# All ten low parts of a job on VectorE instead of seven on GpSimd and three on VectorE

### What does this kernel compute?

```python
x = x + attention(layernorm(x))
x = x + ffn(layernorm(x))
x = x + scan(layernorm(x))     # state = tanh(state * exp(A) + Bu_t), 512 steps
x = x + ffn(layernorm(x))

def ffn(xf):
    tw, ti = top_k(softmax(xf @ router_w + router_b), 8)   # of 64 experts
    tw = tw / sum(tw)
    routed = sum_e cw[e][:, None] * (silu(xf @ w1[e] + b1[e]) @ w2[e] + b2[e])
    shared = sum_i silu(xf @ sw1[i] + sb1[i]) @ sw2[i] + sb2[i]
    return routed + shared
```

### What does the change do?

The seven low parts of a job that GpSimd made one slot behind ScalarE's high part's place in the order (lag 2) are made by VectorE, at the place where it made the other three (lag 3). TensorE waits on one semaphore in place of two. GpSimd keeps the input's high part, the gates' parts and the layernorm's power.

```diff
-LO_POOL = (1, 5, 7, 10, 12, 15, 17)
-LO_DVE = tuple(j for j in SPLIT if j not in LO_POOL)
...
         @block.gpsimd
...
-            def low_part(s):
-                for q, j in behind(s, HI_LAG):
-                    if j in LO_POOL:
-                        n = q * NH + j
-                        pool.wait_ge(hi_ready, nth(SPLIT, q, j))
-                        nc.gpsimd.tensor_tensor(hid_lo[:, n % NPB], hid[:, n % NSB], hid_hi[:, n % NPB].bitcast(F32),
-                                                ALU.subtract).then_inc(lo_pool, 1)
-
-            slots(None, None, low_part, stages)
+            slots(None, None, None, stages)
...
         @block.vector
...
             def low_part(s):
                 for q, j in behind(s, LO_LAG):
-                    if j in LO_DVE:
+                    if j in SPLIT:
                         n = q * NH + j
                         dve.wait_ge(hi_ready, nth(SPLIT, q, j))
                         nc.vector.tensor_tensor(hid_lo[:, n % NPB], hid[:, n % NSB], hid_hi[:, n % NPB].bitcast(F32),
-                                                ALU.subtract).then_inc(lo_dve, 1)
+                                                ALU.subtract).then_inc(lo_ready, 1)
...
         @block.tensor
...
-                    if j in LO_POOL:
-                        pe.wait_ge(lo_pool, nth(LO_POOL, q, j))
-                    else:
-                        pe.wait_ge(lo_dve, nth(LO_DVE, q, j))
+                    pe.wait_ge(lo_ready, nth(SPLIT, q, j))
```

More of the change, by code:

```diff
@@ L297, in program @@
         hi_ready = sem("hi_ready")
-        lo_dve = sem("lo_dve")
-        lo_pool = sem("lo_pool")
+        lo_ready = sem("lo_ready")
         used = sem("used")
```

### What does the profiler show before the change?

The page is one execution under the profiler, slowest core; times in us unless marked ns, Lnnn a source line. Parts: engine busy times, 40 slices in busy tenths (PEclk is TensorE's granted clock), DMA queues, the critical chain, the costliest instruction groups (busy, mean ns, idle before and its releaser), DMA issues.

```text
span 754.1 us, 10170 instructions
## 1 busy us (share of the span) xinstructions
PE 691.9 (92%) x2792; PEld 450.3 (60%) x2792; DVE 554.7 (74%) x1755; ACT 459.0 (61%) x1209; POOL 254.0 (34%) x226
## 2 busy tenths in 40 slices
PE   2899999468999999999999999999999899999996
PEld 1444554245676566656566656666667576677664
DVE  2587776456697878786878787978797868776652
ACT  0336545344667685866586757775868576856563
POOL 0234433013343333433232423342433333424332
PEclk9899999969999999999999999999999999999999
DMA  6600000019476465656547565655666475748490
GB/s 237 182 15 28 14 14 0 0 45 193 93 146 145 93 134 105 130 108 136 101 105 147 115 124 125 127 123 115 123 129 148 90 148 105 155 97 185 99 213 20
DMA packets 54875, 83.21 MB, mean 110 GB/s; under 512 B 6436, under 2 KB 19240, under 8 KB 54440
## 3 DMA queue, kind: packets, MB, share of 16 engines
q1 hardware_dynamic: 54536, 81.12, 50.5%
q10 hardware_dynamic: 288, 1.51, 0.5%
HBM read 78.41 MB, written 4.19 MB: 110 GB/s over the span
## 4 chain that ended last, share of the span: by engine, by line
PE 50%; DVE 20%; ACT 12%; issue 9%; POOL 4%; DMA 3%; SPq 0%; POOLq 0%; DVEq 0%; ACTq 0%
PE bank L933 9%; PE bank L944 5%; PE bank L946 5%; PE bank L945 5%; PE bank L830 4%; ACT bank L567 4%; PE bank L862 4%; DVE u L742 4%; ACT st L580 4%; DVE hid L724 3%; PE bank L930 3%; PE bank L845 3%; PE bank L924 3%; PE bank L925 2%; DVE hid_lo L732 2%
## 5 line engine op out<-in xcount | busy, mean ns | idle before, releaser
L492 POOL TENSOR_TENSOR hid_lo<-hid,hid_hi 128x512 fp32r<-128x512 f32 x112 | 143.8, 1284 | 338.0 <-ACT hid_hi L576 338.0
L567 ACT ACTIVATE bank<-bank,b 128x512 f32<-128x512 f32 x256 | 166.6, 651 | 62.0 <-PE bank L946 61.1
L724 DVE TENSOR_TENSOR hid<-bank,spread 128x512 f32<-128x512 f32 x256 | 174.5, 683 | 36.3 <-ACT bank L567 23.6
L944 PE MATMUL bank<-xh,w1l 128*128 128x512 f32 x320 | 178.8, 559 | 6.7 <-DVE hid L724 6.2
L580 ACT ACTIVATE st<-u 128x2 f32<-128x2 f32 x512 | 104.0, 203 | 111.5 <-DVE u L742 111.0
L933 PE MATMUL bank<-hid,w 128*128 128x512 f32 x320 | 163.1, 591 | 0.0
L742 DVE SCALAR_TENSOR_TENSOR u<-st,aexp,bank 128x2 f32<-128x2 f32 x512 | 107.4, 210 | 70.9 <-ACT st L580 70.5
L946 PE MATMUL bank<-xh,w1h 128*128 128x512 f32 x320 | 126.9, 396 | 0.0
L945 PE MATMUL bank<-xl,w1h 128*128 128x512 f32 x320 | 126.2, 394 | 0.0
L576 ACT CAST hid_hi<-hid 128x512 fp32r<-128x512 f32 x160 | 97.4, 609 | 0.1
L944 PEld LDWEIGHTS bank<-xh,w1l 128*128 128x128 f32 x320 | 60.8, 190 | 48.1 <-DVE hid L724 23.8
(11 more groups left out here) (102 smaller groups left out, 891.1 us busy)
## 6 DMA issues: line engine op xcount, KB each, us to landing
spread<-gates SPq DMA_DIRECT2D x256, 256.0 KB, 9.4
w<-W SPq DMA_DIRECT2D x2, 1280.0 KB, 8.6
xin<-X SPq DMA_DIRECT2D x8, 256.0 KB, 2.8
res<-X SPq DMA_DIRECT2D x16, 128.0 KB, 3.1
gates<-gateT SPq DMA_DIRECT2D x16, 128.0 KB, 2.2
gateT<-gates SPq DMA_DIRECT2D x16, 128.0 KB, 6.2
out<-res SPq DMA_DIRECT2D x16, 128.0 KB, 8.6
rope<-ropes ACTq DMA_DIRECT2D x1, 1024.0 KB, 5.2
```

The lines of the kernel that those rows point to most:

```text
L492: nc.gpsimd.tensor_tensor(hid_lo[:, n % NPB], hid[:, n % NSB], hid_hi[:, n % NPB].bitcast(F32), ALU.subtract).then_inc(lo_pool, 1)
L567: nc.scalar.activation(act_out, hid_ps[n % NHP][:], ACT.Silu, bias=b1[:, j:j + 1]).then_inc(silu_ready, 1)
L724: nc.vector.tensor_tensor(hid[:, n % NSB], hid_ps[n % NHP][:], spread[:, r // GC % NGB, r % GC], ALU.mult).then_inc(gated_ready, 1)
L944: nc.tensor.matmul(first[:], w1l[:, cols], xh[q % 2][:], start=True, stop=False)
```

### How fast was the old version?

| | |
|---|---|
| time, median of 3 runs | 755.62 us (751.85 to 756.3) |
| time of the profiled execution | 755.88 us |
| its span | 754.1 us |
| PE busy | 691.9 us (92%) |
| DVE (VectorE) busy | 554.7 us (74%), 1755 instructions |
| ACT (ScalarE) busy | 459.0 us (61%) |
| POOL (GpSimd) busy | 254.0 us (34%), 226 instructions |

### What was expected?

TensorE holds the pace only part of the time, VectorE and ScalarE the rest: 77 - 9 = 68 us, a third into scan waits leaves 45, 32% makes 14, bank slack leaves 10: 766 us, range 754 to 784.

### What happened to the run time?

New time over old: 1.0326, so slower.

The kernel after takes 779.95 us (median; 777.97 to 780.6), the kernel before 754.89 us in the same comparison (751.85 to 756.3). The ratio is 1.0326, 95% interval 1.0296 to 1.0356: slower by 3.3%. The profiled execution took 779.45 us with a span of 777.6 us, 23.5 us more than the 754.1 us of before.

The account below looks back on a forecast made before the run.

Parts of the forecast that it names:

- the addition fills up VectorE: Feed-forward part: 112 subtractions at a median of 686 ns add 77 us to VectorE, 82 to 83% busy between 200 and 600 us.
- the addition costs nothing where TensorE holds the pace: Feed-forward stretches with gapless matmuls, such as 508 to 520 us: VectorE's added work there was to cost no time.
- VectorE's waits between scan steps: VectorE waits 70.5 us for st between scan steps; perhaps a third of the added 68 us fits there, leaving about 45.
- the share of the chain: VectorE and ScalarE hold the feed-forward chain for 32% of it, turning the remaining 45 us into about 14 us.
- slack in the three banks: Some of the 14 us was to be caught up within three banks of slack, leaving about 10 us.
- VectorE would be about 95% busy: Between 200 and 600 us, the 77 us added were to bring VectorE from 82 to 83% busy to about 95%.
- 9 us of stalls against GpSimd: VectorE's 48 low parts average 874 ns against a median of 686; without GpSimd's low parts, 48 x 0.19 = 9 us go.
- GpSimd's lead of one slot over VectorE: GpSimd could start a low part one slot earlier; VectorE's comes behind its gating, one slot before TensorE needs it; no size.
- The way to the other side: Ending GpSimd stalls on other VectorE work, with 1284 ns shortened to 686, outweighs the fuller queue: about 748 us; faster by over 1%: 0.10.

### Why the prediction had the direction right and the size wrong

The kernel took 779.95 us instead of about 755; the prediction said 766, with a range up to 784. **The main cause is the added work on VectorE where the scan's steps share its queue.** One 128x512 subtraction more on VectorE at the same seven places of a job, with a result that nobody reads, brought the kernel before to 778.91 us, with GpSimd's low parts and TensorE's waits for them as they were. With the change's order and semaphores but 105 of 160 low parts cut to 32 columns the kernel took 753.63 us. And with the scan steps left out of both kernels the change cost 4.4 us (727.88 to 732.28). By slot, 21.4 of the 23.5 us that the span grew fell into the 232 slots with scan steps. Whether it is the steps' own 107 us of work on VectorE or the waits for ScalarE's tanh between them that leave no room stays open, since both went out together.

**That the addition fills up VectorE, which then holds the pace more often, was right.** Its busy time grew by 58.0 us, its share of the chain from 20% to 31%.

**That the addition costs nothing where TensorE holds the pace was right.** TensorE's records fill 94 to 98% of the windows of 100 us from 200 to 700 us in the kernel before (92 to 98 was said), yet only behind the scan did it hold the pace throughout. From slot 280 to slot 319, where the scan is over, VectorE's busy time in 72 us went from 43.43 to 51.93 us, and the part took 61.7 us instead of 61.5.

**That part of the addition falls into VectorE's waits between scan steps was right, and nearly in size.** These waits fell from 70.5 to 50.3 us, so 20 us were filled, where a third of 68 (23 us) was said.

**The step that failed is the next term of the sum, the share of the chain.** The prediction took 68 us, let a third fall into scan waits, multiplied the 45 us that were left by the 32% that VectorE and ScalarE hold of the chain, and cut the 14 us again to 10 for slack in the three banks: 15% of the work was to come through. What came through was 23.5 us of VectorE's 58.0 us more (41%); the other 34.5 us went into time in which VectorE had been idle. The 32% is an average over the wrong stretch. In the kernel before it counts the attention layer, where the two engines hold 18% of the chain, and the slots behind the scan, where they hold 2%. In the slots with scan steps, 232 of 320, their pieces of the chain come to 212 of 432.5 us, 49%. In these slots 21.4 of 42.2 us came through, 51%, and no further cut for banks or scan waits shows. That the scan waits and the chain's share count the same idle time twice is the likely reading of this; no run separates them. The share of the whole run taken once on the records' 77 us would have given 0.32 x 77 = 25 us, close to what came, and the waits taken alone 45 us, far from it; that the first comes out is one case and may be luck.

**That VectorE would be about 95% busy was wrong.** In the four windows of 100 us from 200 to 600 us it had been 80.8 to 83.1% busy (82 to 83 was said), and it came to 86.5 to 87.7%. Records of 0.68 us start 0.60 us apart when they follow each other, so 112 of them add less than 77 us of queue; the stretch grew as well; and 50.3 us of its idle time were still spent waiting for ScalarE's tanh between scan steps. The kernel slowed down before the engine was full. That the fixed order is what keeps this idle time from being filled was argued, not tested.

**That 9 us of stalls against GpSimd would go was wrong.** VectorE's low parts averaged 874 ns before, against a median of 686, and the excess was put down to GpSimd's work that leaves. But none of these 48 ran beside a low part of GpSimd. All 15 stretched ones of before, and all 11 of after, lie beside GpSimd's preparation of the gates (`gate_hi`, `gate_lo`), which stays. The excess was about 9.1 us before and 9.6 us after: nothing went. One such place, first VectorE, then GpSimd in the kernel after:

```profile
209.65 1.75 DVE L721 TENSOR_TENSOR hid_lo<-hid,hid_hi 128x512 fp32r<-128x512 f32 x1
211.32 0.68 DVE L713 TENSOR_TENSOR hid<-bank,spread 128x512 f32<-128x512 f32 x1
...
209.57 1.28 POOL L479 TENSOR_TENSOR gate_lo<-gateT,gate_hi 64x512 fp32r<-64x512 f32 x1
```

The low part starts 0.08 us after `gate_lo`, GpSimd is done at 210.85, and the low part ends 0.55 us later, as if it had run only then. Where the low part started first it kept its 0.68 us, and `gate_lo` took 1.73 to 1.83 us in place of 1.28 (five times in the kernel after). The gating, with one source in PSUM and one in SBUF, averages 683 and 684 ns in the two kernels; in the kernel before 93 of its 256 records ran beside a low part of GpSimd and none took over 692 ns. The Trainium skill ("SBUF — State Buffer", section "Who interferes with whom") says that "A DVE instruction with two SBUF inputs contends with a GpSimd instruction that reads SBUF", and that "Issue order, not op shape, decides who blocks". The trace agrees with both: 1746 ns for the low part behind `gate_lo`, 1830 ns for `gate_lo` behind a low part.

**That GpSimd's lead of one slot over VectorE is lost named a real wait, but no cause.** TensorE's weight loads did wait 60.9 us for low parts instead of 25.7. Yet with the low part ahead of the gating the kernel took 792.05 us: that wait fell to 32.5 us while the one for gated products rose from 18.4 to 56.2. With the low part one slot earlier, behind the gating as in the change, it took 882.73 us, since VectorE then waited 138.1 us for ScalarE's high part.

**The way to the other side did not come about, though its mechanism is there.** By it, stalls against GpSimd stretched other VectorE work too, and their end would bring 748 us. In the kernel before, other VectorE records did run longer beside GpSimd's low parts: seven of the 16 final scalings of the gates took 587 to 770 ns and the others 425, and in the kernel after all 16 took 424 to 428. VectorE's records other than low parts became 5.0 us shorter in sum, against 77.1 us more of low parts. The run with 105 short low parts, without GpSimd's, was 0.3% faster than before.

### What carries over to other kernels?

An operation on an idle engine can be the cheaper one even at nearly twice the time: here 1284 ns on GpSimd hid almost entirely (with 105 of the 112 neither on GpSimd nor at full width on VectorE the kernel took 753.63 us against 755.45), and 686 ns on VectorE cost 0.2 us each (25 us over 112). The Trainium skill ("GPSIMD Engine Reference", section "4.1 Engine selection") gives elementwise work to VectorE, GpSimd being about twice as slow with two inputs. The ratio of 1284 / 686 = 1.87 agrees; yet here the placement on GpSimd was the faster one by 25 us, with VectorE 82% busy in the slots with scan steps (354.23 of 432.50 us).

Where an engine interleaves a serial chain with bulk work, add up the time by stretch, with and without the chain, and take the critical chain's shares from that stretch: here half of the work that VectorE got in the slots with scan steps came through as time (21.4 of 42.2 us), and 0.2 of 8.5 us behind them. Discounts for hiding that are multiplied one on another (two thirds, 32% and a cut for slack) gave 10 us where 25 came. And when a wait grows at one product, give the work to a result that nobody reads before blaming the place: if the loss stays, as here at 778.91 us, it is the queue and not the order.

### What did the runs show of the hardware beyond expectation?

With the low part one slot earlier than in the change, VectorE asked for ScalarE's high part too early, which cost far more than a late low part: 103 us, with 146 waits. In that run TensorE's granted clock also stood at 0.93 to 0.98 in the 100 us windows from 200 to 700 us, against 1.00 in the kernel before. Two levels can be seen in its matmuls' starts, 0.43 us apart and then 0.23 us, which goes with 1.2 and 2.4 GHz (the timeline of that run):

```profile
420.20 0.63 PE L931 MATMUL bank<-xl,w1h 128*128 128x512 f32 x1
...
420.63 0.63 PE L932 MATMUL bank<-xh,w1h 128*128 128x512 f32 x1
...
422.11 0.39 PE L931 MATMUL bank<-xl,w1h 128*128 128x512 f32 x1
...
422.34 0.40 PE L932 MATMUL bank<-xh,w1h 128*128 128x512 f32 x1
```

Just before, between 410 and 420 us, TensorE had been busy for 7.35 of 10 us. In the kernel after there is a single dip of this kind in the windows of 10 us from 180 to 770 us, a clock of 0.83 from 340 to 350 us with TensorE busy for 8.13 of 10 us. The clock is no main part of its loss: the run with the unread subtraction lost the same time with a clock of 1.00 in all these windows. Of the 103 us the lower clock can make 27 us at most, as an estimate: the trace has it at half for 54 us in all from 180 us on. How much it does make was not separated.
